# Expert weights loaded in five pieces, four normalisations on ScalarE, and the first attention's maxima in other banks and another order

**Profiler page.** One profiled execution on the slowest core, in us unless ns is written; L12 is line 12 of the kernel. 1 busy time (PEld: TensorE's weight loads), 2 busy tenths in 40 slices (PEclk: granted clock), 3 DMA queues, 4 the chain that ended last, 5 costly groups with the idle time before them and its releaser, 6 DMA issues.

```text
span 112.9 us, 2696 instructions; the slowest of 8 cores (107.9 to 112.9 us)
## 1 busy us (share of the span) xinstructions
PE 91.6 (81%) x1036; PEld 57.9 (51%) x1039; DVE 80.2 (71%) x226; ACT 54.1 (48%) x124; POOL 41.4 (37%) x93
## 2 busy tenths in 40 slices
PE   4987978794999999955999799976795389985970
PEld 1434633463576775413556445862652157854860
DVE  4338078892959976999949999898928978543541
ACT  0653232754547698981495576565311353024320
POOL 7976524444409940059400020337306522020000
PEclk9999999999679999999999999999769958999999
DMA  1986216893000000000000000020002000000001
GB/s 60 207 250 206 75 46 147 214 329 114 0 6 0 3 9 0 0 0 0 6 0 0 0 0 0 0 73 6 0 0 69 1 6 0 6 0 0 32 15 46
DMA packets 4904, 5.43 MB, mean 48 GB/s; under 512 B 604, under 2 KB 4444, under 8 KB 4764
## 3 DMA queue, kind: packets, MB, share of 16 engines
q1 hardware_dynamic: 3788, 4.07, 12.9%
q10 hardware_dynamic: 1104, 1.20, 3.9%
HBM read 3.43 MB, written 0.26 MB: 33 GB/s over the span
## 4 chain that ended last, share of the span: by engine, by line
PE 42%; DVE 33%; DMA 6%; issue 6%; ACT 4%; POOL 4%; SPq 1%
DVE X L755 7%; DMA WA<-in_wa 6%; PE P L1053 5%; DVE xn L618 5%; DVE negmax L666 3%; PE P L1166 3%; PE S L1197 3%; PE S L999 2%; PE M L948 2%; POOL EX L509 2%; DVE WL L687 2%; DVE u1l L815 2%; DVE stats L607 2%; PE M L1061 2%; PE M L1197 2%
## 5 line engine op out<-in xcount | busy, mean ns | idle before, releaser
L473 POOL TENSOR_TENSOR rstd<-veps,halfneg 128x2 f32<-128x2 f32 x8 | 6.0, 750 | 29.5 <-DVE veps L613 29.5
L666 DVE TENSOR_REDUCE negmax<-S 128x4 f16<-128x512 f32 x16 | 10.3, 691 | 7.7 <-PE S L1004 7.7
L509 POOL TENSOR_SCALAR_AFFINE_SELECT EX<-EX 128x512 f32<-128x512 f32 x16 | 10.2, 663 | 10.5 <-ACT EX L303 10.4
L303 ACT ACTIVATE EX<-S 128x512 f32<-128x512 f32 x16 | 8.7, 595 | 7.0 <-PE S L1031 7.0
L755 DVE SCALAR_TENSOR_TENSOR X<-S,gates,X 128x128 f32<-128x128 f32 x32 | 10.1, 343 | 1.7 <-PE S L1083 1.5
L339 ACT ACTIVATE MIX<-S,gates 128x128 f32<-128x128 f32 x32 | 9.0, 366 | 2.3 <-DVE gates L733 1.8
L1123 PEld LDWEIGHTS P<-MIX,idf 128*128 128x128 f32 x64 | 7.8, 191 | 2.3 <-ACT MIX L339 1.1
L1123 PE MATMUL P<-MIX,idf 128*128 128x128 f32 x64 | 8.4, 280 | 0.6 <-ACT MIX L339 0.6
L618 DVE TENSOR_SCALAR xn<-X,mv,rstd 128x128 f32<-128x128 f32 x16 | 7.1, 484 | 1.7 <-POOL rstd L473 1.6
L368 ACT COPY EX<-S 128x512 f32<-128x512 f32 x8 | 4.4, 588 | 6.5 <-PE S L1152 6.5
L1053 PE MATMUL P<-EX,Vpad 128*32 128x128 f32 x128 | 7.1, 297 | 0.1
(11 more groups left out here) (219 smaller groups left out, 216.7 us busy)
## 6 DMA issues: line engine op xcount, KB each, us to landing
We<-in_We SPq DMA_DIRECT2D x1, 1280.0 KB, 9.9
Qst<-QS SPq DMA_DIRECT2D x8, 64.0 KB, 1.9
kbits<-in_kbits SPq DMA_DIRECT2D x1, 448.0 KB, 8.2
WB<-in_wb ACTq DMA_DIRECT2D x1, 400.0 KB, 7.0
Kst<-KS SPq DMA_DIRECT2D x6, 64.0 KB, 2.5
Vst<-VS SPq DMA_DIRECT2D x3, 128.0 KB, 7.6
X<-in_x SPq DMA_DIRECT2D x2, 128.0 KB, 4.9
ctxT<-in_ctxT ACTq DMA_DIRECT2D x2, 128.0 KB, 3.6
```

Of the source, the lines that this page charges most:

```text
L303: A.activation(EX[n % (2 * PLACES)][:, :, :].rearrange("s q t -> s (q t)"), AB[i % 2][:, :], ACT.Exp)\
L509: g.affine_select(out=ex[:, :, :], in_=ex[:, :, :], compare_op=ALU.is_ge, fill=0.0, base=0, pattern=[[0, QUADS], [1, T]], channel_multipli ...
L666: vb.later(v.tensor_reduce(negmax[:, b % 2, :, i, MAXROW], VB[i % 2][:, :].rearrange("t (q s) -> t q s", q=QUADS), AX.X, ALU.max, negate=T ...
```

**Old kernel.**

| what | value |
|---|---|
| time, median of 3 runs (range) | 113.6 us (112.88 to 113.96) |
| the profiled execution: its own time, its span | 114.61 us, 112.9 us |
| TensorE busy, weight loads | 91.6 us (81%), 57.9 us (51%) |
| VectorE busy | 80.2 us (71%) |
| ScalarE busy | 54.1 us (48%) |
| GpSimd busy | 41.4 us (37%) |
| chain that ended last, by engine | TensorE 42%, VectorE 33%, transfers 6%, issue 6%, ScalarE 4%, GpSimd 4% |

**Computes.**

```python
x = x + tanh(g_xattn[0]) * softmax_attention(layernorm(x), ctx)     # 16 heads of 8, causal
x = x + tanh(g_ffn[0])   * mixture(layernorm(x))                    # gates: softmax, top 2 of 20
x = x + tanh(g_xattn[1]) * linear_attention(layernorm(x), ctx)      # elu(q)+1, elu(k)+1, causal
x = x + tanh(g_ffn[1])   * sign_mlp(layernorm(x))                   # 256 -> 512 -> 512 -> 128

def layernorm(x):
    return (x - mean(x)) / sqrt(var(x) + 1e-5)
```

**Patch.**

- The expert weights come in five transfers instead of one. Each piece waits until so many of the sixteen maxima have been made; the last big transfer, the bits of the perceptron's weights (448 KB), waits for the twelfth.
- Four of the eight normalisations (layer 1's second half, layer 2's second half, both of layer 3) go to ScalarE as `scale * x + shift`. For them VectorE makes the negative mean, and GpSimd multiplies it by the inverse deviation.
- In the first attention the second pair of maxima of sequence 0 is made in two other banks. The low part of layer 2's values and the minima for its keys are made ahead of the first maxima, the low part of the second half's queries after them, and the `keep_warm` matmuls are set anew.
- The last multiplication of the perceptron's first weights goes from GpSimd to ScalarE, and the order of the groups of expert weights against the mixture's steps is shifted.

The lines that only declare tiles and semaphores are left out.

```diff
 NEG = -1e30
+SCALED = ((1, 1), (2, 1), (3, 0), (3, 1))
 SCALE1 = 32.0
...
         P, VB, AB = [P0, P1], [S0, S1], [S2, S3]
+        maxima_bank = lambda b, i: (S2, M1)[i % 2] if (b, i // 2) == (0, 1) else VB[i % 2]
         XP = [S0, S1, M1]
...
                 stack(Qst, 1, QS, LOW, hcols(h), f"q_stacked{h}")
-            sp.dma_start(We[:, :, :].rearrange("d e n -> d (e n)"), a["We"]).then_inc(S["we_in"], 16)
+            def experts(k, maxima):
+                span = slice(EQ * k, EQ * k + EQ)
+                sp.wait_ge(S["max_ps"], maxima)
+                sp.dma_start(We[:, span, :].rearrange("d e n -> d (e n)"), a["We"][:, EQ * D * k:EQ * D * (k + 1)])\
+                    .then_inc(S[f"we_in{k}"], 16)
+            experts(CONVERTED[0], 2)
+            experts(CONVERTED[1], 4)
             sp.wait_ge(S["v1_hi"], 1)
             stack(Vst, 0, VS, HIGH, slice(0, W), "v_stacked")
+            experts(CONVERTED[2], 6)
             stack(Vst, 1, VS, HIGH, slice(0, W), "v_stacked")
+            experts(CONVERTED[3], 8)
             sp.wait_ge(S["v1_lo"], 1)
             stack(Vst, 2, VS, LOW, slice(0, W), "v_stacked")
+            experts(CONVERTED[4], 10)
+            sp.wait_ge(S["max_ps"], 12)
             sp.dma_start(kbits[:, :], a["kbits"]).then_inc(S["kbits_in"], 16)
...
+            def normalise(layer, h):
+                act.wait_ge(S["ln_shift"], SCALED.index((layer, h)) + 1)
+                for b in seqs(h):
+                    last = A.activation(xn[:, b, :], X[:, b, :], ACT.Identity, bias=shift[:, b:b + 1], scale=rstd[:, b:b + 1])
+                last.then_inc(S["scaled"], 1)
             def queries_high(h):
...
-                if k == CONVERTED[0]:
-                    act.wait_ge(S["we_in"], 16)
+                act.wait_ge(S[f"we_in{k}"], 16)
                 span = slice(EQ * k, EQ * k + EQ)
...
+            def mlp_first_weights():
+                act.wait_ge(S["sign_doubled"], 1)
+                act.wait_ge(S["w0_differences"], 1)
+                A.activation(w0[:, :], w0[:, :], ACT.Copy, scale=sg[:, 2:3]).then_inc(S["w0_ready"], 1)
             def mlp_last_weights():
...
             turned(0, 1, S1)
+            values1_high()
             queries_high(1)
-            values1_high()
+            keys1_exp()
             gate_factors()
...
             exponentials(0, 0)
-            keys1_exp()
             exponentials(0, 1)
...
             maxima_placed(3)
+            experts_high(1)
             exponentials(3, 0)
...
             load_table(ACT.Exp, 2)
-            experts_high(1)
+            experts_high(4)
             gate_exp(0)
             load_table(ACT.Gelu, 3)
-            experts_high(4)
+            experts_high(2)
             scaled_products(0, 0, 0)
...
             scaled_products(0, 0, 1)
-            experts_high(2)
+            normalise(1, 1)
             mixture_input(1)
...
             mlp_hidden_weights()
+            mlp_first_weights()
             linear_scores(0, 0)
             linear_scores(0, 1)
+            normalise(2, 1)
             linear_scores(1, 0)
...
             linear_scores(2, 0)
+            normalise(3, 0)
             linear_scores(2, 1)
...
             relu_high(u1h, 0, 0, L1, "l1_ps", "u1_hi")
+            normalise(3, 1)
             mlp_input(1)
...
                 g.tensor_tensor(rstd[:, half], veps[:, half], halfneg[:, half], ALU.pow).then_inc(S["ln_rstd"], 1)
+                if (layer, h) in SCALED:
+                    pool.wait_ge(S["ln_rstd"], 2 * layer + h + 1)
+                    pool.wait_ge(S["ln_mean"], SCALED.index((layer, h)) + 1)
+                    g.tensor_tensor(shift[:, half], negmean[:, half], rstd[:, half], ALU.mult).then_inc(S["ln_shift"], 1)
...
                 pool.wait_ge(S["kbits_in"], 16)
-                g.tensor_scalar(sg[:, 2:3], sg[:, 0:1], 2.0, None, ALU.mult)
+                pool.wait_ge(S["normed"], HALVES + 2)
+                g.tensor_scalar(sg[:, 2:3], sg[:, 0:1], 2.0, None, ALU.mult).then_inc(S["sign_doubled"], 1)
                 g.tensor_copy(w0[:, :], k0[:, 0, :])
                 step(g.tensor_copy(k0b[:, :], k0[:, 1, :]))
-                step(g.tensor_tensor(w0[:, :], w0[:, :], k0b[:, :], ALU.subtract))
-                g.tensor_scalar(w0[:, :], w0[:, :], sg[:, 2:3], None, ALU.mult).then_inc(S["w0_ready"], 1)
+                g.tensor_tensor(w0[:, :], w0[:, :], k0b[:, :], ALU.subtract).then_inc(S["w0_differences"], 1)
...
             inverse_deviation(1, 1)
+            inverse_deviation(2, 0)
             mlp_first_weights()
-            inverse_deviation(2, 0)
             denominators(0)
...
                 v.tensor_scalar_add(veps[:, half], mv[:, half, 1], EPS).then_inc(S["ln_var"], 1)
+                if (layer, h) in SCALED:
+                    v.tensor_scalar_mul(negmean[:, half], mv[:, half, 0], -1.0).then_inc(S["ln_mean"], 1)
...
                         dve.wait_ge(S["pads_ready"], 1)
-                    vb.later(v.tensor_reduce(negmax[:, b % 2, :, i, MAXROW], VB[i % 2][:, :].rearrange("t (q s) -> t q s", q=QUADS),
+                    vb.later(v.tensor_reduce(negmax[:, b % 2, :, i, MAXROW], maxima_bank(b, i)[:, :].rearrange("t (q s) -> t q s", q=QUADS),
                                              AX.X, ALU.max, negate=True))
...
             keys_low(1)
+            values1_low()
+            keys1_min()
             maxima(0, 0)
+            maxima(0, 1)
             queries_low(1)
-            maxima(0, 1)
-            values1_low()
             maxima(1, 0)
-            keys1_min()
+            keys1_phi()
             maxima(1, 1)
+            maxima(2, 0)
             output_prepared()
-            maxima(2, 0)
-            keys1_phi()
             maxima(2, 1)
...
             rest_prepared()
+            experts_low(1)
             mixture_input_low(0)
...
             moments(1, 1)
-            experts_low(1)
             mix(0, 0, 3)
-            normalise(1, 1)
             experts_low(4)
-            mix(0, 3, 6)
+            mix(0, 3, 5)
             experts_low(2)
-            mix(0, 6, 9)
+            mix(0, 5, 9)
             mixture_input_low(1)
...
             linear_scores(0, 0)
-            normalise(2, 1)
             linear_scores(0, 1)
...
             linear_scores(2, 0)
-            normalise(3, 0)
             linear_scores(2, 1)
...
             relu_low(u1l, u1h, 0, 0, L1, "u1_hi", "u1_lo")
-            normalise(3, 1)
+            mlp_input_low(1)
             relu_low(u1l, u1h, 0, 1, L1, "u1_hi", "u1_lo")
-            mlp_input_low(1)
             relu_low(u0l, u0h, 1, 0, L0, "u0_hi", "u0_lo")
...
-                pe.wait_ge(S["normed"], 2 * layer + h + 1)
+                if (layer, h) in SCALED:
+                    pe.wait_ge(S["scaled"], SCALED.index((layer, h)) + 1)
+                else:
+                    pe.wait_ge(S["normed"], 2 * layer + h + 1 - sum(x < (layer, h) for x in SCALED))
                 if layer == 0 and h == 0:
...
                     n = PLACES * b + i
-                    if n >= 2:
+                    if (b, pair) == (1, 0):
+                        pe.wait_ge(S["vb_free"], n - PLACES + 1)
+                    elif b:
                         pe.wait_ge(S["vb_free"], n - 1)
+                if (b, pair) == (0, 1):
+                    pe.wait_ge(S["q_lo"], 1)
+                    pe.wait_ge(S["k_lo"], HALVES)
                 for q in range(QUADS):
                     for i in pairs:
-                        mm(VB[i % 2][:, cols(q)], Qst[quad(i), q, cols(b)], Kst[quad(i), q, cols(b)],
+                        mm(maxima_bank(b, i)[:, cols(q)], Qst[quad(i), q, cols(b)], Kst[quad(i), q, cols(b)],
                            start=q == 0, stop=False, tile_position=(QROWS * i, 0))
...
                     for c in range(T // QROWS):
-                        within = VB[i % 2][quad(c), :].rearrange("t (q s) -> t q s", q=QUADS)[:, :, quad(c)]
+                        within = maxima_bank(b, i)[quad(c), :].rearrange("t (q s) -> t q s", q=QUADS)[:, :, quad(c)]
                         last = mm(within, idb[quad(c), quad(c)], later[quad(c), quad(c)].unsqueeze(1).broadcast_to([QROWS, QUADS, QROWS]),
...
             maxima(0, 0)
-            pe.wait_ge(S["k_lo"], HALVES)
-            keep_warm(M1, 3)
             maxima(0, 1)
-            keep_warm(M1, 4)
+            pe.wait_ge(S["v1_lo"], 1)
+            keep_warm(P0, 3)
+            maxima(1, 0)
+            keep_warm(P0, 2)
             maxima_turned(0)
-            maxima(1, 0)
-            keep_warm(M1, 2)
+            keep_warm(P0, 3)
             scores(0, 0)
+            keep_warm(P0, 2)
             maxima(1, 1)
-            keep_warm(M1, 3)
+            output_bias()
             scores(0, 1)
-            output_bias()
+            keep_warm(P0, 3)
             for b in range(1, NB):
...
             weigh_keys(1)
-            keep_clock(2)
+            keep_clock(4)
             project_out(0, "o1_ready", 1, Wo1, Y1[0], "y1_ps")
```

(8 more changed lines are left out.)

**Effect.** Run time went down by 7.1%.

| kernel | median of runs (range) | ratio to the kernel before (95% interval) |
|---|---|---|
| before | 113.78 us (112.88 to 115.03) | 1 |
| changed | 105.59 us (105.04 to 106.97) | 0.9289 (0.9197 to 0.9381) |

The change takes 7.1% off, 8.2 us between the medians. In some executions the cores of one die have a lower granted clock than the other's and the time is longer; ratios leave these out, and where the last two experiments have too few of the kernel before left for an interval, the text gives the times that count.

A forecast was written before the change was run, and what follows sets the result against it. VectorE's maxima were taken to pace the first attention until TensorE's stall, and VectorE most of the mixture's chain. The sum was 113.6 - 1.8 - 0.6 - 1.0 - 0.9 + 0.9 = 110.2 us, range 107.8 to 113.0.

The forecast's parts named there:

- the three later normalisations: Layer 2's second half and layer 3, moved to ScalarE: one more GpSimd step each, 0.3 us lost each, 0.9 in all.
- The transfers: First attention, row of small matmuls: pacing the expert weights removes TensorE's 1.82 us stall, about 1.8 us gained.
- The maxima: First attention: low values and minima moved into VectorE's idle time before the first maximum, 1.42 us at most, 1.0 counted.
- The normalisation in the mixture: Layer 1's second normalisation taken from VectorE frees 0.97 us in the mixture; 0.9 us gain counted.
- The clock: Some clock comes back with the stall gone: 0.6 us of the 5.0 us between cores 0 and 6.
- The other side: ScalarE late, three later steps cost 750 ns or more each, clock falls elsewhere: about 115 us; slower by over 1%: 0.07.

The follow-up runs named there:

- the last two experiments: Kernel before with only its transfers paced: 112.22 us; changed kernel with the first expert piece as changed, other four in one transfer, last layer's bits not held back: 107.51 us.

**Why the prediction was wrong.**

The forecast was 110.2 us with a range from 107.8; measured were 105.59. The gain was 8.2 us and the forecast 3.4. The main cause of the outcome is that four parts of the change each took away waits of TensorE of their own, most of them for VectorE. On core 0, whose clock was full before and after, the waits that went (for low parts of weights 2.5 us, for maxima 1.3, for the linear attention's masks 1.0, for the perceptron's input 0.9) sum to 5.7 us beside the 6.3 us that it gained; its TensorE was as busy as before (88 us). Put back one at a time, the one transfer, the old order of the experts, the normalisations on VectorE and the old first attention cost 2.7, 1.7, 2.2 and 0.7% of the time before; the sum of 7.3 covers the change's 7.1%, as far as intervals of about a point each allow. The forecast came near the size of two of the four parts. It missed the other two, by about 3.0 us (the three later normalisations, with the wrong sign) and 1.9 us (the order of the experts, left out), which together come close to the 4.6 us by which it was too high; its other differences nearly cancel (0.6 us one way, 0.5 and 0.2 the other).

- **The transfers: right in kind, with a second way missed.** The forecast counted 1.8 us for a stall of TensorE behind the one big transfer of expert weights and 0.6 us of clock, 2.4 us in all. With the one transfer put back the changed kernel took 109.17 us, 2.7% of the time before, or about 3 us. The forecast missed a second cost: in that run ScalarE, which must pass its list in order, waited for the weights too, up to 3.2 us on a core. With the transfers alone changed the kernel before took 112.22 us against 113.36 and 114.86, about 1.9 us less. The stall as an instruction supply held up is borne out: in the eight traced kernels each of 38 such stalls ended 1.1 to 1.6 us after a packet of 16,384 bytes on the instruction queue, though no run changed the supply alone.
- **The maxima: right, as far as the noise allows.** Low values and minima ahead of the first maximum and the second pair in other banks were counted at 1.0 us. With the first attention as before the kernel took 106.86 us (0.7%, about 0.8 us, not clear of the noise); TensorE's two waits of 0.69 and 0.57 us came back on every core.
- **The order of the experts: missed.** The forecast had only the normalisation that left VectorE in the mixture, 0.9 us. It passed over the lines of the diff that convert the second group of expert weights earlier. Before, TensorE waited twice for low parts of weights, 1.18 and 1.23 us on the slowest core, and the waits view named VectorE's conversion as their end. With the old order put back the changed kernel took 108.12 us (1.7%, about 1.9 us), and one of the two waits was back. In the mixture, from the first half's expert gates to the second's, this was 1.0 us (14.9 against 13.9); the rest goes with more stretches of half clock.
- **The three later normalisations: wrong sign.** They were counted as a loss of 0.3 us each, for a further GpSimd step on the chain. The step is 0.20 us. But VectorE has to do other work on the way to TensorE's next matmuls, and that was delayed by the normalisation. With all four back on VectorE the kernel took 108.62 us (2.2%, about 2.5 us), and TensorE's wait for VectorE's masks was back with up to 1.68 us. That is about 0.4 us in the mixture and 2.1 behind it. On a core with full clock the part behind the mixture got 1.1 us longer, so by this estimate about half of what the three are worth comes through the clock.
- **The normalisation in the mixture: right in sign, its size hangs on the order.** It was counted at 0.9 us. Put back with the new order of the experts it cost 0.4 us (14.3 against 13.9 us from the first half's gates to the second's, on the median core). With the old order it had been worth more: 16.3 us in the kernel before, 14.9 with all of the change but the order.
- **The clock: too small.** Core 0, whose clock was full before, gained 6.3 us; the slowest core gained 9.6. Half-speed stretches over the eight cores went from 18 to 3 in the traced executions. They didn't go with the stall, as the forecast had it: with the transfers alone changed 13 stayed. With the one transfer, the old order of the experts or the normalisations put back alone they were 12, 12 and 8 again, in one traced execution each.
- **The other side** (115 us, ScalarE late and the GpSimd step dear) did not come: at the three later normalisations ScalarE was free, and began 0.03 or 0.04 us after the GpSimd step ended; in the mixture it was busy, and began 0.26 to 0.28 us after.

The step that failed most is the sign of the three later normalisations, counted as 0.9 us lost and worth about 2.1 us gained. The timeline of the kernel before, core 6, shows what they stood in the way of:

```profile
77.65 1.82 POOL L527 TENSOR_SCALAR_AFFINE_SELECT EX<-EX 128x512 f32<-128x512 f32 x3
77.73 1.24 DVE L618 TENSOR_SCALAR xn<-X,mv,rstd 128x128 f32<-128x128 f32 x2 [0.23 <-POOL rstd L473]
...
78.88 1.87 DVE L793 TENSOR_TENSOR EX<-S,triT 128x512 f32<-128x512 f32 x3
79.61 0.23 PEld L1152 LDWEIGHTS S<-Qst,Vst 32*128 32x128 f16 x8 [1.84 <-DVE EX L793]
79.62 0.40 PE L1152 MATMUL S<-Qst,Vst 32*128 32x128 f16 x8 [1.67 <-DVE EX L793]
```

VectorE's next masks (EX) begin only as the pair of normalisations ends, and TensorE waits 1.67 us for them. In the chain of the changed kernel, core 1, the same place reads (start, us, what):

```profile
70.44 0.73 POOL rstd L502
...
71.23 0.20 POOL shift L506
...
71.46 0.89 ACT xn L270 x2
```

The chain got 0.20 us longer by the GpSimd step and 0.35 us shorter at the normalisation, and the masks run beside it. The chain of the kernel before had shown this as a step of VectorE's time alone; what an engine's next instruction was waiting for had to be read from the waits.

**What to carry to other kernels.**

Price a moved step by what stood behind it in its old engine's list as well as by its own length: each wait of the tensor engine that names that engine is a candidate, and the waits view lists them with their sizes. A big load that nobody needs soon belongs in pieces, spread over the stretch in which it is idle, with the first needed piece first: here it held up an engine that reads none of it, by its instructions, and one that must pass it in order. The first piece in time mattered most: with the other four in one transfer the stage of the maxima got only about 0.3 us longer. With many cores the slowest counts, so read a core with full clock beside it to tell work from clock.

**What the runs showed of the hardware.**

A pair of normalisations on VectorE took 0.60 us in the first layer of the kernel before, with GpSimd's only larger steps there a small mask and a conversion, and 1.24 us with GpSimd's causal masks beside it (77.65 to 79.47 us); on ScalarE it took 0.88 us with the same masks beside it, and 0.89 us in the mixture with no GpSimd step beside it. The Trainium skill ("SBUF — State Buffer", "Who interferes with whom") says that this kind of VectorE instruction can take the port pair that VectorE shares with GpSimd, depending on its operands, and that ScalarE waits for no one. The trace agrees with 1.24 against 0.60 us, and with 0.88 against 0.89 us, and no run here took GpSimd's masks away to show it by itself.

GpSimd's power of 128x2 numbers takes 0.70 us, its product of the same size 0.19 us.

The stall of TensorE differed from core to core in one execution of the kernel before, from 0.71 to 2.37 us. On core 6, with 1.82 us, the granted clock fell to half at 29.2 us, 2.2 us after it; on cores 0 and 5, with 0.93 and 0.71 us, it stayed full in this stage. Of the two cores with 1.27 us, core 4 fell to half at 26.6 us and core 3 did not in this stage. One stretch at half clock cost 1.6 us in the mixture: 16.5 against 14.9 us between the same two steps, on two cores of one execution.
